# Zeros by a select on POOL in place of a mask matmul on PE, in two attention stages of a decoder

## The chip, the core and the metric

The kernel runs on one core of one Trainium2 chip. Its time is device microseconds of one launch, the median of three runs. The engines are called PE (TensorE, matmuls; PEld is its weight load), ACT (ScalarE), DVE (VectorE), POOL (GpSimd) and SP (SyncE, which only issues transfers here).

## The reference

A batch of 32 sequences of 128 tokens with 128 features goes through two decoder layers. Each adds to x, after a layernorm, a self-attention, a cross-attention over a given context and a mixture of experts. The first layer's attentions are a fixed-point one and a cross-attention with a length mask. The second layer has the two that the change touches:

```python
# local attention (16 heads of 8): causal inside chunks of CS = 64 tokens
mask = jnp.triu(jnp.ones((CS, CS), dtype=bool), k=1)
attn = jnp.where(mask, jnp.float32(-65000.0), attn)
attn = jax.nn.softmax(attn, axis=-1)
out_local = jnp.einsum('bhcqk,bhckd->bhcqd', attn, v)
...
# second cross attention (rope on q and k): padding, and causal over all 128 tokens
scores = jnp.where(pad, scores, -jnp.inf)
scores = jnp.where(causal, scores, -jnp.inf)
attn = jax.nn.softmax(scores, axis=-1)
out = jnp.einsum('bhnm,bmhd->bnhd', attn, v).reshape(b, s, d)
```

The local attention also adds a gated mean of the values of the chunk before.

## The kernel before

The kernel runs its six parts one after the other, each as a block of five instruction streams, one for each engine, that meet by semaphores. The function `attention` is called three times: `cross0` (no causal mask), `local` and `cross1`. A tile is one sequence of 128 tokens (t = 0 to 31); four tiles make a group (g = 0 to 7), for which the projections of q, k and v are made at once, with the queries and keys split into three bf16 parts that go through DRAM to the row layout of the scores.

For each tile the 16 heads are taken in four quads of four heads. `scores` (L735, L738) makes the scores with queries on partitions, for the row maxima: DVE reduces each quad over its keys (`maxima`, L936). `scores_t` makes the transposed scores, keys on partitions: L754 lays down the mask for the whole bank of 512 columns (identity times a constant), L757 adds the four heads' products, L759 subtracts the maxima. ACT takes exponentials of a quad (`exps`, L847) into eT, one of two buffers of 128 x 16 x 128 f32. `av` (L773) multiplies them with the values, with a column of ones for the denominators. `take_o` (L853, ACT) copies the result, `out_turn` (L782, PE) turns it, DVE divides (L956, L962), in the local stage POOL adds the far part (`far_mix`, L1061), `out_back` (L787, PE) turns it back, ACT copies (L858), `out_proj` (L791, PE) projects, and DVE adds it to x. `max_turn` (L744) transposes the maxima of the next tile.

The order on each engine is written out by hand: `unrolled` walks over steps n, and in each step calls each stage with tile n - lag, in the order of the list. Lags: XT 2, QM 3, KM 4, VM 5, FA 6, SN 10 (scores), ST 11 (scores_t, exps), AV 12, OR 13 (the output). `of_group` lets a stage act only for the first tile of a group. So a group's stages fall on steps by n modulo 4. POOL's list before has, for the local stage, far_mix; far_up and far_value; rest2 and low of q; rest2 and low of k; rest1 of q; rest1 of k (L1031, L1035, L1039); and the rstd of the layernorm (L180, L183). The second cross stage has the sum of the rotation (`rotated`, L1027) in place of the three far parts. ACT makes the high part of q and of k (L822) at the end of its step. PE's list:

```python
unrolled([(OR, out_turn),
          (SN, lambda t: scores(t, 0)), (ST, lambda t: scores_t(t, 0)),
          (SN, lambda t: scores(t, 1)), (ST, lambda t: scores_t(t, 1)),
          (SN, lambda t: scores(t, 2)), (OR, out_back), (ST, lambda t: scores_t(t, 2)),
          (SN, lambda t: scores(t, 3)), (OR, out_proj), (ST, lambda t: scores_t(t, 3)),
          (AV, lambda t: av(t, 0)), (AV, lambda t: av(t, 1)), (SN, max_turn),
```

Of the kernel before, what the change touches and what calls it, by code (L numbers as in the profile page):

```python
# [16 lines left out]
ALU = mybir.AluOpType  # L17
# [3 lines left out]
B, S, D = 32, 128, 128  # L21
# [27 lines left out]
CS = 64  # L49
# [10 lines left out]
def need(eng, sem, value):  # L60

    if isinstance(value, int) and value <= 0:
        return
    eng.wait_ge(sem, value)
# [471 lines left out]
def unrolled(stages):  # L536

    lags = max(lag for lag, _ in stages)
    for n in range(B + lags):
        for lag, stage in stages:  # L540
            if 0 <= n - lag < B:
                stage(n - lag)


def of_group(stage):

    def at(t):
        if t % GB == 0:
            stage(t // GB)
    return at  # L550


def attention(nc, ios, common, kind, w, loaded):
# [6 lines left out]
    x_sb, ident, ident_b = common["x"], common["ident"], common["ident_b"]  # L560
    scr_q, scr_k, scr_m = common["scr_q"], common["scr_k"], common["scr_m"]
    cross, rope, masked = kind != "local", kind == "cross1", kind != "cross0"
    rows = XROWS if cross else KROWS
    scale = float(HD) ** -0.5
    with ExitStack() as ctx:
# [26 lines left out]
        eT = [sc.sb(f"eT{i}", [128, H, S], F32) for i in range(2)]  # L592
# [25 lines left out]
        s = Signals(sc)  # L618

        XT, QM, KM, VM, FA, SN, ST, AV, OR = 2, 3, 4, 5, 6, 10, 11, 12, 13  # L620
# [10 lines left out]
        with nc.Block() as block:  # L631
# [45 lines left out]
            def _(pe):  # L677
# [68 lines left out]
                def scores_t(t, c):  # L746

                    j, p = t % GB, (t // GB) % 2
                    if c == 0:
                        pe.wait_ge(s["mt_taken"], t + 1)  # L750
                    need(pe, s["exp_done"], 4 * t + c - 1)
                    bank, at = st_ps[c % 2], slice(j * S, (j + 1) * S)
                    if masked:
                        nc.tensor.matmul(bank[:], ident_b[:], common[kind + "_mask_t"][:].unsqueeze(1).to_broadcast([128, 4, S]),  # L754
                                         start=True, stop=False)
                    for h in range(4):
                        nc.tensor.matmul(bank[:, h, :], kT[p][0:rows, 4 * c + h, at], qT[p][0:rows, 4 * c + h, at],  # L757
                                         start=not masked, stop=False)
                        m = nc.tensor.matmul(bank[:, h, :], common["pick"][:, 4 * c + h, :], mT[t % 2][:],  # L759
                                             start=False, stop=(not masked or h == 3))  # L760
                    m.then_inc(s["st_done"], 1)

                def av(t, half):

                    g, j = t // GB, t % GB
                    pe.wait_ge(s["exp_done"], 4 * t + 2 * half + 2)
                    if half == 0:
                        pe.wait_ge(s["v_taken"], g + 1)
                        need(pe, s["o_taken"], t)
                    for e in range(2):  # L770
                        for i in range(4):
                            n = 4 * half + i
                            m = nc.tensor.matmul(o_ps[VW * i:VW * (i + 1), half, :], vp[:, g % VB, j, n, VW * e:VW * (e + 1)],  # L773
                                                 eT[t % 2][:, 2 * n + e, :], start=(e == 0), stop=(e == 1))
                    if half == 1:
                        m.then_inc(s["av_done"], 1)
# [17 lines left out]
                if cross:  # L794
                    pe.wait_ge(s["ones_in"], 32)
# [6 lines that stand above are left out]
                          (XT, of_group(ln_turn)), (QM, of_group(queries)), (KM, of_group(keys)), (VM, of_group(values))]  # L802
                         + ([(VM, of_group(far_dots)), (FA, of_group(cum_values))] if kind == "local" else []))
# [216 lines left out]
            @block.gpsimd  # L1020
            def _(pool):
                def ln_rstd(g):
                    ln.rstd(pool, g)

                def rotated(x, g):
                    pool.wait_ge(s["taken_" + x], g + 1)
                    nc.gpsimd.tensor_tensor(full[x][:], tc[:], ts[:], ALU.add).then_inc(s["sum_" + x], 1)  # L1027

                def rest1(x, g):
                    pool.wait_ge(s["hi_" + x], g + 1)  # L1030
                    nc.gpsimd.tensor_tensor(r1[x][:], full[x][:], parts[x][:, 0, :], ALU.subtract).then_inc(s["r1_" + x], 1)  # L1031

                def rest2(x, g):
                    pool.wait_ge(s["mid_" + x], g + 1)
                    nc.gpsimd.tensor_tensor(r2[x][:], r1[x][:], parts[x][:, 1, :], ALU.subtract).then_inc(s["r2_" + x], 1)  # L1035

                def low(x, g):
                    pool.wait_ge(s["r2_" + x], g + 1)
                    nc.gpsimd.tensor_copy(parts[x][:, 2, :], r2[x][:]).then_inc(s["lo_" + x], 1)  # L1039

                def far_up(g):

                    pool.wait_ge(s["ez_done"], g + 1)
                    need(pool, s["gate_done"], g)
                    nc.gpsimd.tensor_scalar(ez2[:], ez[:], 2.0, 2.0, ALU.mult, ALU.add).then_inc(s["ez_up"], 1)

                def far_value(g):
                    pool.wait_ge(s["gate_done"], g + 1)
                    pool.wait_ge(s["cm_taken"], g + 1)
                    need(pool, s["far_mix"], GB * (g - VB + 1))  # L1050
                    nc.gpsimd.tensor_tensor(far[g % VB][:].rearrange("p (n e) -> p n e", e=HD),
                                            cm[:].rearrange("p (n e) -> p n e", e=HD),
                                            gate[:].unsqueeze(2).to_broadcast([128, GB * H, HD]), ALU.mult)\
                        .then_inc(s["far_done"], 1)

                def far_mix(t):
                    g, j = t // GB, t % GB
                    pool.wait_ge(s["norm_done"], t + 1)
                    pool.wait_ge(s["far_done"], g + 1)
                    need(pool, s["or_done"], t)  # L1060
                    nc.gpsimd.tensor_tensor(oh[:], on[:], far[g % VB][:, j * D:(j + 1) * D], ALU.add).then_inc(s["far_mix"], 1)  # L1061

                ln.preset(pool)
                nc.gpsimd.memset(nmp[:], 0.0).then_inc(s["preset"], 1)
                for i in range(VB):
                    nc.gpsimd.memset(vp[:, i], 0.0).then_inc(s["preset"], 1)
                pool.wait_ge(s["preset"], 1 + VB)
                if not rope:
                    for e in range(2):
                        nc.gpsimd.memset(vp[:, :, :, :, 48 * e + HD], 1.0).then_inc(s["preset"], 1)  # L1070
                sums = [] if not rope else [(QM + 1, of_group(lambda g: rotated("q", g))), (KM + 1, of_group(lambda g: rotated("k", g)))]
                distant = [] if kind != "local" else [(VM + 1, of_group(far_up)), (FA + 1, of_group(far_value))]
                unrolled(([(OR, far_mix)] if kind == "local" else []) + sums + distant
                         + [(QM + 2, of_group(lambda g: rest2("q", g))), (QM + 2, of_group(lambda g: low("q", g))),
                            (KM + 2, of_group(lambda g: rest2("k", g))), (KM + 2, of_group(lambda g: low("k", g))),
                            (QM + 1, of_group(lambda g: rest1("q", g))), (KM + 1, of_group(lambda g: rest1("k", g))),
                            (0, of_group(ln_rstd))])


def bf16_parts(value):  # L1080
# [786 lines left out]
```

## Time and profile before

| | |
|---|---|
| three runs | 2076.28, 2078.75, 2078.82 us; median 2078.75 |
| profiled execution | 2074.02 us, its span 2072.2 us |
| mean granted clock of PE | 0.935 |
| busy share of the span | PE 87%, PEld 66%, DVE 54%, ACT 52%, POOL 31% |
| first transposed quad to its last exponential | local 1322 to 1560 us of the span, second cross 1622 to 1885 us, roughly |

In a row of a timeline the first number is the start in us from the span's start, the second the time in us; then engine, line, operation, what is written and read, and in brackets how long the engine stood idle before it and for what. A matmul's listed time includes its way through the array, so that consecutive ones overlap; POOL's spans are rough. In a row of stretches each engine has its busy us and its count of instructions.

### The profile page before, as it was taken

What the parts mean: (1) busy time and instruction counts of PE and PEld (TensorE: products, weight loads), DVE (VectorE), ACT (ScalarE), POOL (GpSimd) and SP (SyncE); (2) the same over time, 40 slices, a digit from 0 to 9 for tenths busy, and PEclk for the clock granted to TensorE, in tenths of its full rate; (3) what the DMA queues carried; (4) which work ended last, traced back from release to release, by engine and by line L of the source; (5) the groups of instructions that cost most, each with busy time, mean ns of one, the idle gap of its engine ahead of it and who ended that gap; (6) DMA issues with size and microseconds to landing.
All of it is one profiled execution on the core that took longest, in us unless ns stands there. A gap on an engine that the chain in (4) does not pass through costs nothing. (4 is left out here: it accounts for less than half of the span.)

```text
span 2072.2 us, 46774 instructions
## 1 busy us (share of the span) xinstructions
PE 1797.3 (87%) x16918; PEld 1371.9 (66%) x16918; DVE 1117.7 (54%) x3110; ACT 1075.3 (52%) x2831; POOL 646.0 (31%) x789
## 2 busy tenths in 40 slices
PE   5999999999389988999999996799994699998177
PEld 3677777776277775777777774578772476776177
DVE  4788888877467652222222223466554567665134
ACT  4999999999155553333333332355541344443022
POOL 2666666666422200000000002323313323211545
PEclk9999999999689999999999998799996799997589
DMA  6000000000355520000000002444321443423131
GB/s 205 2 2 2 0 0 0 0 1 1 80 141 132 135 58 1 1 1 1 0 0 0 0 1 93 119 116 101 93 55 45 110 116 88 121 65 113 70 104 54
DMA packets 50197, 115.31 MB, mean 56 GB/s; under 512 B 8232, under 2 KB 41042, under 8 KB 45918
## 3 DMA queue, kind: packets, MB, share of 16 engines
q1 hardware_dynamic: 47210, 106.65, 19.4%
q0 software_dynamic: 2816, 6.37, 0.9%
q8 instruction: 109, 1.79, 0.4%
q14 instruction: 62, 0.51, 0.1%
HBM read 82.38 MB, written 31.13 MB: 55 GB/s over the span
## 5 line engine op out<-in xcount | busy, mean ns | idle before, releaser
L1217 ACT ACTIVATE top_hT<-top_h_ps,L_ffn_b_sb 128x512 f32<-128x512 f32 x256 | 173.6, 687 | 223.6 <-PE top_h_ps L1155 223.1
L1164 PEld LDWEIGHTS top_y_ps<-down_sb,top_hT 128*128 128x128 f32 x2048 | 238.6, 192 | 30.1 <-issue 29.9
L847 ACT ACTIVATE cross_eT<-cross_st_ps 128x512 f32<-128x512 f32 x256 | 153.8, 602 | 192.8 <-PE cross_st_ps L759 191.3
L936 DVE TENSOR_REDUCE cross_nm<-cross_sn_ps 128x4 f32<-128x512 f32 x256 | 171.3, 685 | 131.4 <-PE cross_sn_ps L738 131.0
L1164 PE MATMUL top_y_ps<-down_sb,top_hT 128*128 128x128 f32 x2048 | 238.8, 275 | 0.0
L1155 PE MATMUL top_h_ps<-top_xT,up_sb 128*128 128x512 f32 x512 | 232.4, 597 | 0.0
L1326 DVE SCALAR_TENSOR_TENSOR top_acc<-top_y_ps,top_wt,top_acc 128x128 f32<-128x128 f32 x224 | 63.0, 344 | 310.5 <-PE top_y_ps L1164 310.5
L511 POOL TENSOR_TENSOR a_tw<-a_ex,a_rec 128x512 f32<-128x512 f32 x128 | 142.5, 1134 | 128.6 <-DVE a_rec L458 128.6
L422 DVE SCALAR_TENSOR_TENSOR a_qkv_i<-a_sg,a_qkv_ps 128x512 int32<-128x512 bf16 x192 | 125.0, 678 | 82.7 <-ACT a_sg L352 82.7
L1155 PEld LDWEIGHTS top_h_ps<-top_xT,up_sb 128*128 128x128 f32 x512 | 93.1, 192 | 93.5 <-issue 93.2
L376 ACT ACTIVATE a_ex<-a_dc 128x128 f32<-128x128 f32 x512 | 150.0, 297 | 1.3 <-DVE a_dc L446 1.1
L757 PE MATMUL cross_st_ps<-cross_qT,cross_kT 75*128 75x128 bf16 x1024 | 148.5, 222 | 0.2
L274 PE MATMUL a_qkv_ps<-a_xT,L_attn_w_qkv_sb 128*128 128x512 f32 x256 | 133.1, 624 | 17.9 <-DVE a_qkv_i L422 11.3
L759 PE MATMUL cross_st_ps<-cross_mT,c_pick_sb 128*128 128x128 bf16 x1024 | 148.4, 222 | 0.0
L847 ACT ACTIVATE local_eT<-local_st_ps 128x512 f32<-128x512 f32 x128 | 76.8, 600 | 102.8 <-PE local_st_ps L759 101.5
L936 DVE TENSOR_REDUCE local_nm<-local_sn_ps 128x4 f32<-128x512 f32 x128 | 87.3, 686 | 76.4 <-PE local_sn_ps L738 76.0
L738 PE MATMUL cross_sn_ps<-cross_kT,cross_qT 75*128 75x128 bf16 x1024 | 102.9, 224 | 25.1 <-DMA cross_kT<-scr_m 15.9
L759 PEld LDWEIGHTS cross_st_ps<-cross_mT,c_pick_sb 128*128 128x128 bf16 x1024 | 101.9, 99 | 16.2 <-issue 0.3
L180 POOL TENSOR_SCALAR top_ln_ve<-top_ln_mv 128x4 f32<-128x4 f32 x8 | 1.5, 194 | 354.1 <-DVE top_ln_mv L173 354.1
L352 ACT ACTIVATE a_sg<-a_qkv_ps 128x512 bf16<-128x512 f32 x192 | 107.0, 590 | 5.8 <-PE a_qkv_ps L274 3.9
L738 PEld LDWEIGHTS cross_sn_ps<-cross_kT,cross_qT 75*128 75x128 bf16 x1024 | 77.0, 101 | 44.6 <-DMA cross_kT<-scr_m 16.1
L757 PEld LDWEIGHTS cross_st_ps<-cross_qT,cross_kT 75*128 75x128 bf16 x1024 | 103.5, 101 | 1.2 <-ACT cross_eT L847 0.5
(293 smaller groups left out, 4115.2 us busy)
## 6 DMA issues: line engine op xcount, KB each, us to landing
cross_qT<-scr_q SPq DMA_DIRECT2D x48, 384.0 KB
local_qT<-scr_q SPq DMA_DIRECT2D x24, 384.0 KB
cross_kT<-scr_k SPq DMA_DIRECT2D x32, 256.0 KB
scr_q<-cross_parts_q SPq DMA_DIRECT2D x16, 384.0 KB, 3.6
scr_k<-cross_parts_k SPq DMA_DIRECT2D x16, 384.0 KB, 7.5
cross_kT<-scr_k SPq DMA_DIRECT2D x16, 384.0 KB
scr_x<-top_blank SPq DMA_DIRECT2D x10, 520.0 KB, 7.4
top_xs<-scr_x SPq DMA_DIRECT2D x10, 520.0 KB, 3.7
```

What stands on the lines that cost most here:

```text
L274: m = nc.tensor.matmul(bank[:], wqkv[:, j * H * HD0 + hp * 128:j * H * HD0 + (hp + 1) * 128], xT[:], start=True, stop=True)
L376: m = nc.scalar.activation(ex[hp % 2][:, h2, cols], dc[:, h2, cols], ACT.Exp, scale=1.0 / FX, accum_out=sm[:, 4 * h2 + a:4 * h2 + a + 1])
L422: nc.vector.scalar_tensor_tensor(qkv_i[j][:], sg[j][:], -0.5, qkv_ps[(3 * hp + j) % 2][:], ALU.mult, ALU.add).then_inc(qkv_int, 1)
L511: nc.gpsimd.tensor_tensor(tw[:, h2, :].rearrange("p (a m) -> p a m", a=4), ex[p][:, h2, :].rearrange("p (a m) -> p a m", a=4), rec[p][:, 4 ...
L738: m = nc.tensor.matmul(bank[:, h, :], qT[p][0:rows, 4 * c + h, at], kT[p][0:rows, 4 * c + h, at], start=not masked, stop=(not masked or h ...
L757: nc.tensor.matmul(bank[:, h, :], kT[p][0:rows, 4 * c + h, at], qT[p][0:rows, 4 * c + h, at], start=not masked, stop=False)
L759: m = nc.tensor.matmul(bank[:, h, :], common["pick"][:, 4 * c + h, :], mT[t % 2][:], start=False, stop=(not masked or h == 3))
L847: nc.scalar.activation(eT[t % 2][:, 4 * c:4 * c + 4, :], st_ps[c % 2][:], ACT.Exp, scale=scale)\
L936: nc.vector.tensor_reduce(nm[:, 4 * c:4 * c + 4], sn_ps[c % 2][:], AX.X, ALU.max, negate=True)\
L1155: nc.tensor.matmul(h_ps[c][:], w["up"][:, e, c * 128:(c + 1) * 128], xT[:], start=True, stop=True)\
L1164: m = nc.tensor.matmul(y_ps[e % 2][:, b, :], hT[e % 2][:, c, b * S:(b + 1) * S], w["down"][:, e, c, :], start=(c == 0), stop=(c == FC - 1))
L1217: h = nc.scalar.activation(hT[e % 2][:, c, :], h_ps[c][:], ACT.Relu, bias=w["up_bias"][:, e, c:c + 1])
```

## The change

The mask matmul of the transposed scores (L754) is left out in the two masked stages; the scores for the maxima keep theirs (L735). Each head's two products now start and stop on their own. The exponentials of pairs that the mask would have excluded are thus no zeros. POOL writes the zeros instead, quad by quad, when ACT has done the quad: a select in place over eT that keeps key m and query n where n - m >= 0 and fills 0 elsewhere; in the local stage ahead of it a memset of keys 0 to 63 for queries 64 to 127. `av` waits for POOL's `kept` instead of ACT's `exp_done`. The four new stages, lag ST, stand at the end of POOL's list. DMA transfers are the same.

```diff
                     bank, at = st_ps[c % 2], slice(j * S, (j + 1) * S)
-                    if masked:
-                        nc.tensor.matmul(bank[:], ident_b[:], common[kind + "_mask_t"][:].unsqueeze(1).to_broadcast([128, 4, S]),
-                                         start=True, stop=False)
                     for h in range(4):
                         nc.tensor.matmul(bank[:, h, :], kT[p][0:rows, 4 * c + h, at], qT[p][0:rows, 4 * c + h, at],
-                                         start=not masked, stop=False)
+                                         start=True, stop=False)
                         m = nc.tensor.matmul(bank[:, h, :], common["pick"][:, 4 * c + h, :], mT[t % 2][:],
-                                             start=False, stop=(not masked or h == 3))
+                                             start=False, stop=True)
...
-                    pe.wait_ge(s["exp_done"], 4 * t + 2 * half + 2)
+                    pe.wait_ge(s["kept" if masked else "exp_done"], 4 * t + 2 * half + 2)
...
+                def keep_causal(t, c):
+
+                    heads = slice(4 * c, 4 * c + 4)
+                    pool.wait_ge(s["exp_done"], 4 * t + c + 1)
+                    if kind == "local":
+                        nc.gpsimd.memset(eT[t % 2][0:CS, heads, CS:S], 0.0).then_inc(s["across"], 1)
+                        pool.wait_ge(s["across"], 4 * t + c + 1)
+                    nc.gpsimd.affine_select(eT[t % 2][:, heads, :], eT[t % 2][:, heads, :], pattern=[[0, 4], [1, S]],
+                                            compare_op=ALU.is_ge, fill=0.0, base=0, channel_multiplier=-1).then_inc(s["kept"], 1)
...
-                            (0, of_group(ln_rstd))])
+                            (0, of_group(ln_rstd))]
+                         + ([(ST, lambda t, c=c: keep_causal(t, c)) for c in range(4)] if masked else []))
```

## Rows read from the trace of the kernel before

**Rows 1.** Busy time by stretch: local, second cross, end of first cross stage.
```profile
1400.00:1420.00 20.00, 20.00 (x276) 16.31 (x275) 11.49 (x32) 10.49 (x27) 6.49 (x9) 1.00 0.36 101
1700.00:1720.00 20.00, 18.87 (x243) 13.42 (x240) 14.18 (x42) 8.55 (x19) 6.63 (x7) 1.00 0.45 101
740.00:760.00 20.00, 16.52 (x238) 14.59 (x236) 9.75 (x27) 8.32 (x20) 0.00 (x0) 0.83 0.28 64
```

**Rows 2.** Timeline of PE, local stage: a mask matmul and the next matmul.
```profile
1420.86 0.38 PE L754 MATMUL local_st_ps<-c_local_mask_t_sb,c_ident_b_sb 128*128 128x512 bf16 x1
1421.08 0.22 PE L757 MATMUL local_st_ps<-local_qT,local_kT 72*128 72x128 bf16 x1
```

**Rows 3.** Timeline of PE, local stage: out_back in five successive steps.
```profile
1423.11 0.28 PE L787 MATMUL local_m_ps<-c_ident_sb,local_oh 128*128 128x128 f32 x1
...
1430.70 0.33 PE L787 MATMUL local_m_ps<-c_ident_sb,local_oh 128*128 128x128 f32 x1
...
1439.07 0.28 PE L787 MATMUL local_m_ps<-c_ident_sb,local_oh 128*128 128x128 f32 x1
...
1446.89 0.28 PE L787 MATMUL local_m_ps<-c_ident_sb,local_oh 128*128 128x128 f32 x1
...
1454.29 0.28 PE L787 MATMUL local_m_ps<-c_ident_sb,local_oh 128*128 128x128 f32 x1
```

**Rows 4.** Timeline of POOL, local stage, over the same steps.
```profile
1422.32 0.45 POOL L1061 TENSOR_TENSOR local_oh<-local_on,local_far 128x128 f32<-128x128 f32 x1 [5.22 <-DVE local_on L962]
1427.69 1.15 POOL L1031 TENSOR_TENSOR local_r_q<-local_full_q,local_parts_q 128x512 f32<-128x512 f32 x1 [4.91 <-ACT local_parts_q L822]
1428.92 0.19 POOL L180 TENSOR_SCALAR local_ln_ve<-local_ln_mv 128x4 f32<-128x4 f32 x1
...
1430.19 0.46 POOL L1061 TENSOR_TENSOR local_oh<-local_on,local_far 128x128 f32<-128x128 f32 x1
...
1435.35 1.15 POOL L1031 TENSOR_TENSOR local_r_k<-local_full_k,local_parts_k 128x512 f32<-128x512 f32 x1 [2.73 <-ACT local_parts_k L822]
...
1441.00 0.61 POOL L1039 CAST local_parts_k<-local_r_k 128x512 bf16<-128x512 f32 x1
...
1447.21 1.07 POOL L1051 TENSOR_TENSOR local_far<-local_cm,local_gate 128x512 f32<-128x512 f32 x1 [0.67 <-PE local_m_ps L787]
```

**Rows 5.** Lines of POOL, whole span: passes over 128x512, and a memset.
```profile
L511 POOL TENSOR_TENSOR a_tw<-a_ex,a_rec 128x512 f32<-128x512 f32 x128 | 142.5, 1134 | 128.6 <-DVE a_rec L458 128.6
L529 POOL TENSOR_SCALAR a_af<-a_ai 128x512 f32<-128x512 int32 x128 | 82.5, 645 | 10.5
...
L1027 POOL TENSOR_TENSOR cross_full_q<-cross_tc,cross_ts 128x512 f32<-128x512 f32 x8 | 10.4, 1296 | 114.8 <-DVE cross_ts L915 114.8
...
L1039 POOL CAST cross_parts_k<-cross_r_k 128x512 bf16<-128x512 f32 x16 | 9.8, 610 | 1.0
...
L1620 POOL MEMSET top_blank<- 128x260 f32 x1 | 0.3, 314 | 67.7 <-POOLq L631 67.7
```

**Rows 6.** Timeline of ACT: take_o of successive tiles without group work, both stages.
```profile
1540.48 0.37 ACT L853 COPY local_o_sb<-local_o_ps 128x256 f32<-128x256 f32 x1 [0.44 <-PE local_o_ps L773]
1547.54 0.37 ACT L853 COPY local_o_sb<-local_o_ps 128x256 f32<-128x256 f32 x1 [0.44 <-PE local_o_ps L773]
...
1851.56 0.37 ACT L853 COPY cross_o_sb<-cross_o_ps 128x256 f32<-128x256 f32 x1 [0.44 <-PE cross_o_ps L773]
1858.62 0.37 ACT L853 COPY cross_o_sb<-cross_o_ps 128x256 f32<-128x256 f32 x1 [0.44 <-PE cross_o_ps L773]
```

**Rows 7.** Timelines of POOL, PE and SP in the second cross stage.
```profile
1713.50 1.02 POOL L183 TENSOR_TENSOR cross_ln_rs<-cross_ln_ve,cross_ln_power 128x4 f32<-128x4 f32 x1
...
1718.32 1.08 PE L773 MATMUL cross_o_ps<-cross_eT,cross_vp 128*32 128x128 f32 x32
...
1725.91 0.39 PE L735 MATMUL cross_sn_ps<-c_cross_mask_sb,c_ident_b_sb 128*128 128x512 bf16 x1 [0.79 <-DVE cross_nm L936]
...
1727.56 2.25 SPq L646 DMA_DIRECT2D cross_qT<-scr_q  x3
```

## The prediction, made before the changed kernel ran

> **What bounds the kernel now.** I read the views in this order: busy time by stretch, to see what fills the two masked stages; the timeline of TensorE (PE), for what one mask matmul occupies; the timelines of PE and GpSimd (POOL) over one group of four tiles, for what POOL does when; the grouped lines of POOL, for prices. In the local stage PE is busy 20.00 of 20 us and POOL 6.49; in the second cross stage PE 18.87, POOL 6.63 [rows 1]. So the masked stages are set by PE, and POOL looks two thirds free. But busy time is no occupancy: the mask matmul is listed with 0.38 us, and the next matmul starts 0.22 us after it [rows 2]. What counts is the start distance. POOL's free time is no free time either, for POOL takes its work in a written order: in it some instruction often waits for an input made late in a step, and all that is written behind it waits too.
>
> **What is removed.** One 512-column matmul for each quad of heads: 32 tiles x 4 = 128 in each stage, 0.215 us each by start distance, so 0.86 us a tile, at most 55 us over both stages. Not all of it arrives. Call the four kinds of steps 0 to 3, by the step number modulo 4. Within a step PE meets out_turn, the quads, out_back after the third score quad, then out_proj, av, max_turn. In the local stage out_back needs far_mix of the same tile: it ends at 1422.77 and out_back starts at 1423.11 [rows 3, 4], so of the 0.43 us saved ahead of out_back some 0.26 is left, then 0.215 for each of the two quads behind it: 0.7 us a tile. A tile without group work takes 7.06 us in both stages [rows 6]; locally it would take 6.35. In the second cross stage out_back needs only VectorE (DVE); there the tail gives 0.8 a tile (three quads in full, the fourth mostly hidden behind DVE's max_parts). In group steps DVE's extra work already holds PE: 0.79 us before one score quad [rows 7], more than three quads save, so that kind gives nothing; I take 0.65 for the kind without it and 0.4 for the two with rotations, 1.5 us per four tiles (bounds 0 and 3.4). Cross total: 6 groups x 1.5 + 8 tiles x 0.8 = 15 us.
>
> **What is added, and its price.** 256 selects over 128x512 f32 on POOL, and in the local stage 128 memsets of 64x256 with a wait between memset and select. The memset: 0.31 us, by the memset of 260 elements [rows 5]; a hand-over on POOL costs about 0.08 (1428.84 to 1428.92 [rows 4]); so 0.48 us with two of them. The select is in no row. Passes of the same shape give the bounds: a one-input cast takes 0.61, a one-input arithmetic pass 0.645, two-input passes 1.13, 1.15 and 1.30 [rows 4, 5]. The select reads one tensor but also has to form an index and compare it, so I put k = 0.9 us, midway between the one-input 0.645 and the two-input 1.15, and keep 0.61 and 1.30. A local quad costs POOL k' = k + 0.48 = 1.38 us, a tile 5.5 us; a cross tile 3.6.
>
> The Trainium skill ("GPSIMD Engine Reference", section 7, Performance pitfalls for Q7 kernels) says that a compare-and-select body runs at 2.03 cycles an element, or 1.03 when unrolled by two. [...] No row of this trace shows a select.
>
> **Where it queues.** The new selects stand last in POOL's list: behind far_mix, the rests and casts of q and k, and the layernorm's rstd, all of the same step; and the next step's far_mix stands behind them. Count from out_back to out_back; before, the five starts 1423.11, 1430.70, 1439.07, 1446.89, 1454.29 [rows 3] give 7.59, 8.37, 7.82, 7.40 us.
> Kind 0: POOL waits for the high part of q, which ScalarE (ACT) makes at the end of its step, then does rest1 and rstd, and is free at 1430.19, 7.08 after out_back [rows 4]; 6.86 with the last quad's saving. Only then can the selects of a tile start whose exponentials were there long before. Then 4k', and far_mix with its hand-over (1430.19 to 1430.70: 0.51): 7.37 + 4k' = 12.89, so +5.30.
> Kind 1: rest1 of k starts 4.65 after out_back (1435.35), 4.43 with the saving; its end plus a hand-over is 5.64, and 5.64 + 4k' + 0.51 = 11.67: +3.30.
> Kind 2: low of k ends at 1441.61, 2.54 after out_back: 3.11 + 4k' = 8.63: +0.81.
> Kind 3: far_value ends at 1448.28: 1.96 + 4k' = 7.48: +0.08.
> Together +9.5 us a group, where the saving alone would be -2.8. Six groups overlap the selects: +57, less 1.4 as the last has no rstd. In the tail POOL's cycle is 4k' + 0.6 = 6.1 us, under PE's 6.35, so 7 tiles save 4.9. At the drain the last selects stand bare, +2. Local: +53 us.
> In the second cross stage nothing on PE waits for POOL before av at the end of the following step. In kind 0 POOL is free at 1714.52; four selects, back to back, end near 1718.2; av started at 1718.32 [rows 7], would be reached 0.65 sooner, and needs the last two selects only for its second half, about 0.43 later: 0.1 us x 6. So -14.5. The q parts are cast about 2 us later there, but SP sends the q rows only 8 us after they are written, at 1727.56 [rows 7], when the old tile lets go of the buffer; that hides it. Without that cover it would be 2 us a group, 12 in all. DVE, ACT and the transfers have no new work.
> One more term: in 20 us at the end of the first cross stage PE idled 3.5 us, and their mean granted clock was 0.83 [rows 1]: 6.8 us at the 1.2 GHz level, if the rest ran at 2.4. That costs between 0 and (6.8 - 3.5)/2 = 1.7 us a long wait; I take 0.9 for one in each of six groups: +5.
>
> **The sum.** +53 - 14.5 + 5 = +43 us. The profiled execution took 2074.0, which would become 2117; the median of before lies 4.7 above it, so for the timed runs 2122. With k = 0.61 and no clock loss: 6 x 5.2 - 1.4 - 4.9 + 1 = +26 local, with cross -15, +11: 2085 from the profiled time. With k = 1.30: six groups of 15.9 less 1.4, a tail of +4.5 and the drain's +3 make +101 local; cross falls to -5, as av waits 1.7 a group; with 10 for the clock +106, 2185.
>
> **The rivals.** (1) Faster: the select is short. In POOL's order it turns at k = 0.42 us: kinds 0 and 1 lose 8k' - 2.4 and kinds 2 and 3 then save 0.7 each, so the local loss, 6(8k' - 3.8) - 5, equals the cross gain. At 0.3 it gives 2073. If far_mix were never held, the saving lands whole: -22 local, -15 cross, 2042. For it: POOL's busy share. Against: no full-size pass in the trace is under 0.61, and the two late starts of kinds 0 and 1 are there at any price. (2) The select costs more than any pass of its shape, say 2 us: then POOL is the bound nearly everywhere. A local group grows by 27 us, its tail tile by 3.5; a cross group, taken as long as a local one (31.2 us), has 10.3 of POOL's old work (a third [rows 1]) and 33.3 of selects, so grows by 12, its tail tile by 1.3: about +190 and +84, 2353. Against it: one input and a regular pattern. For it: POOL's pow takes 1 us on 4 elements (the 1.02 us before 1430.19 is one), so not all of its operations go at a pass's pace. (3) The removed matmul gives nothing, because the chain from out_proj through DVE to max_turn sets the step: then the same stalls without the 15 and the 5, 2142; within the range.
>
> **How the numbers follow.** Held far_mix with k between 0.61 and 1.30, rival 3 included: 0.79; rival 1: 0.08 faster and 0.04 about even; rival 2: 0.09. The time is that of the likeliest, 2122; the range its bounds, 2085 to 2185, which leaves out the first two rivals. A measurement of this kernel tells no change from one of less than about 0.2%. Faster 0.08, same 0.04, slower 0.88.
>
> **What would show it.** The line of the local out_back with POOL as releaser, 12 long waits of 3 to 6 us; the select's mean near 0.9; the group's out_back distances near 12.9, 11.7, 8.6, 7.5; local tail tiles near 6.35 and cross ones near 6.3. It is wrong if the select is outside 0.61 to 1.30, if POOL's hand-overs are far from 0.08, or if PE waits elsewhere, at av above all.

## The result, and the profile after

Four runs of the changed kernel gave a median of **2120.89 us** (2115.69 to 2128.55), beside 2077.52 us (2074.91 to 2078.82) for the kernel before on the same chip: a ratio of **1.0213, 95% interval 1.0179 to 1.0248**, slower. The profiled execution took 2118.85 us with a span of 2117.1 us; before it was 2074.02 us and 2072.2 us.

Below, "the local stage" runs from the first copy of its inputs by ACT to the last out_proj of PE, and "the cross stage" from there to the first row of the part that follows. The local stage grew from 287.4 to 326.1 us (+38.7), the second cross stage from 328.7 to 333.6 (+4.9), and 1.2 us lies elsewhere. So the cross stage, which was forecast to gain 14.5 us, gained nothing, and the local stage lost less than forecast.

The grouped lines of POOL in the kernel after, by shape, give the price of what was added (columns as in [rows 5]).
```profile
L1029 POOL TENSOR_SCALAR_AFFINE_SELECT local_eT<-local_eT 128x512 f32<-128x512 f32 x128 | 81.5, 637 | 9.1
L1029 POOL TENSOR_SCALAR_AFFINE_SELECT cross_eT<-cross_eT 128x512 f32<-128x512 f32 x128 | 78.9, 634 | 74.9 <-ACT cross_eT L844 74.8
L1027 POOL MEMSET local_eT<- 64x256 f32 x128 | 39.4, 308 | 0.0
```
A select costs 0.64 us, close to the one-input arithmetic pass (0.645 in [rows 5]) and not midway to the two-input ones. The Trainium skill ("GPSIMD Engine Reference", section 7, Performance pitfalls for Q7 kernels) has two rates for a compare-and-select body, 2.03 and 1.03 cycles an element. With the 1.2 GHz that the same page of the Trainium skill states, 512 elements take, as an estimate, 0.87 or 0.44 us. The trace rules out the slower rate, as the listed 0.64 us lies below its 0.87; what makes up the 0.20 us above the faster one, no run here separates.

The same kind of step as in [rows 4], on the timeline of POOL in the kernel after, local stage:
```profile
1413.70 1.15 POOL L1038 TENSOR_TENSOR local_r_q<-local_full_q,local_parts_q 128x512 f32<-128x512 f32 x1 [4.31 <-ACT local_parts_q L819]
...
1416.20 0.30 POOL L1027 MEMSET local_eT<- 64x256 f32 x1
1416.58 0.65 POOL L1029 TENSOR_SCALAR_AFFINE_SELECT local_eT<-local_eT 128x512 f32<-128x512 f32 x1
1417.16 0.30 POOL L1027 MEMSET local_eT<- 64x256 f32 x1
1417.54 0.63 POOL L1029 TENSOR_SCALAR_AFFINE_SELECT local_eT<-local_eT 128x512 f32<-128x512 f32 x1
...
1420.04 0.45 POOL L1068 TENSOR_TENSOR local_oh<-local_on,local_far 128x128 f32<-128x128 f32 x1
```
POOL idles 4.31 us for the high part of q while the selects stand behind it, though ACT has done the last of their exponentials by 1412.06; then it runs four quads at 0.96 us each (1416.58 to 1417.54), and only then far_mix, which PE wants. This is the order that the prediction described. Its effect on PE is on PE's timeline, to be held against [rows 3]: out_back in five successive steps, and two of the tail.
```profile
1409.45 0.33 PE L784 MATMUL local_m_ps<-c_ident_sb,local_oh 128*128 128x128 f32 x1
1420.55 0.33 PE L784 MATMUL local_m_ps<-c_ident_sb,local_oh 128*128 128x128 f32 x1 [4.18 <-POOL local_oh L1068]
1431.74 0.33 PE L784 MATMUL local_m_ps<-c_ident_sb,local_oh 128*128 128x128 f32 x1 [2.00 <-POOL local_oh L1068]
1439.97 0.33 PE L784 MATMUL local_m_ps<-c_ident_sb,local_oh 128*128 128x128 f32 x1
1447.30 0.33 PE L784 MATMUL local_m_ps<-c_ident_sb,local_oh 128*128 128x128 f32 x1
...
1565.70 0.33 PE L784 MATMUL local_m_ps<-c_ident_sb,local_oh 128*128 128x128 f32 x1
1572.10 0.33 PE L784 MATMUL local_m_ps<-c_ident_sb,local_oh 128*128 128x128 f32 x1
```
The distances are 11.10, 11.19, 8.23 and 7.33 us, 37.85 a group beside 31.18 before, and 6.40 in the tail. In other groups the second distance reaches 12.08.

What the prediction did not have shows on DVE. Here are its timeline and POOL's, first in the local stage, then in the cross stage, kernel after.
```profile
1434.21 0.72 DVE L939 CAST local_nmp<-local_nm 128x16 bf16<-128x16 f32 x1
...
1736.50 0.61 DVE L939 CAST cross_nmp<-cross_nm 128x16 bf16<-128x16 f32 x1
```
```profile
1434.02 0.64 POOL L1029 TENSOR_SCALAR_AFFINE_SELECT local_eT<-local_eT 128x512 f32<-128x512 f32 x1
1434.60 0.30 POOL L1027 MEMSET local_eT<- 64x256 f32 x1
...
1736.45 0.63 POOL L1029 TENSOR_SCALAR_AFFINE_SELECT cross_eT<-cross_eT 128x512 f32<-128x512 f32 x1 [0.73 <-ACT cross_eT L844]
```
A cast of 16 columns takes 0.175 us when nothing disturbs it. The one at 1434.21 begins under a select and ends at 1434.93, when the memset behind that select ends (1434.90); the one at 1736.50 ends at 1737.11, the select at 1737.08. Of the 32 casts of L939 in the cross stage 19 are longer than 0.27 us, and 18 of these end 0.03 us after a select does. DVE's instruction is listed as running, but it stands until POOL's is done. These casts prepare the row maxima that max_turn on PE waits for. Over the cross stage, the grouped lines of DVE before and after, first the residual, which stands ahead of the last quad's maxima on DVE:
```profile
L972 DVE TENSOR_TENSOR x_sb<-x_sb,cross_ybo 128x128 f32<-128x128 f32 x32 | 11.8, 368 | 1.1
...
L942 DVE CAST cross_nmp<-cross_nm 128x16 bf16<-128x16 f32 x32 | 5.6, 175 | 1.1
```
```profile
L969 DVE TENSOR_TENSOR x_sb<-x_sb,cross_ybo 128x128 f32<-128x128 f32 x32 | 17.0, 532 | 1.1
...
L939 DVE CAST cross_nmp<-cross_nm 128x16 bf16<-128x16 f32 x32 | 9.9, 310 | 1.1
```

Finally busy time by stretch, kernel after: the local stage, the cross stage, and the 6.30 us that follow PE's wait of 4.18 us (columns as in [rows 1]). Under it the same of the kernel before; its last line is the stretch of the same work as the one of 6.30 us.
```profile
1283.00:1609.10 326.10, 258.89 (x3163) 206.65 (x3164) 161.59 (x430) 139.20 (x312) 192.84 (x366) 0.87 0.32 79
1609.10:1942.70 333.60, 245.45 (x3106) 187.90 (x3105) 218.41 (x593) 121.97 (x264) 161.68 (x219) 0.89 0.35 86
...
1420.55:1426.85 6.30, 6.30 (x73) 5.52 (x74) 2.43 (x9) 2.52 (x6) 2.21 (x3) 0.73 0.18 64
```
```profile
1282.10:1569.50 287.40, 262.43 (x3291) 203.74 (x3292) 154.46 (x430) 136.57 (x312) 79.82 (x110) 0.93 0.36 89
1569.50:1898.20 328.70, 270.12 (x3234) 197.36 (x3233) 204.24 (x592) 125.31 (x264) 84.04 (x91) 0.90 0.35 88
...
1430.70:1435.90 5.20, 5.20 (x75) 4.49 (x76) 3.84 (x12) 2.92 (x8) 2.32 (x3) 1.00 0.23 79
```
The work that took 5.20 us at a granted clock of 1.00 takes 6.30 at 0.73 behind the wait, with two mask matmuls fewer.

### The profile page after: what moved, and what is told of

It is laid out like the page before. It is cut to its first block and busy times, and to the rows that moved or that the text cites. A ratio compares the mean times of both kernels' runs of the same rounds, so it can differ in the third digit from the quotient of the medians.

```text
span 2117.1 us, 46650 instructions
## 1 busy us (share of the span) xinstructions
PE 1770.5 (84%) x16662; PEld 1366.3 (65%) x16662; DVE 1138.9 (54%) x3110; ACT 1073.9 (51%) x2831; POOL 836.6 (40%) x1173
## 5 line engine op out<-in xcount | busy, mean ns | idle before, releaser
L754 PE MATMUL cross_st_ps<-cross_qT,cross_kT 75*128 75x128 bf16 x1024 | 150.3, 224 | 0.2
L1029 POOL TENSOR_SCALAR_AFFINE_SELECT cross_eT<-cross_eT 128x512 f32<-128x512 f32 x128 | 78.9, 634 | 74.9 <-ACT cross_eT L844 74.8
L754 PEld LDWEIGHTS cross_st_ps<-cross_qT,cross_kT 75*128 75x128 bf16 x1024 | 104.5, 102 | 0.6 <-ACT cross_eT L844 0.6
```

## The experiments

Two theories stood at the start. **Queue**: the loss is POOL's written order, far_mix behind the late selects; where far_mix doesn't wait, the change gains. **Contention**: selects also hold other engines, wherever they stand. Rivals were that the removed matmul is worth nothing and that av waits for POOL; for the second, no wait of PE's av for POOL stands in the cross stage of the kernel after. The stage lengths, and the medians against the kernel before on the same chip:

| kernel | local us | cross us | median us | ratio (95%) |
|---|---|---|---|---|
| before | 287.4 | 328.7 | 2077.52 | |
| after | 326.1 | 333.6 | 2120.89 | 1.0213 (1.0179 to 1.0248) |
| e1 matmul removed, no selects | 272.8 | 313.1 | 2046.43 | 0.9853 (0.9821 to 0.9884) |
| e2 before + cross selects on a spare buffer | 288.2 | 338.8 | 2089.74 | 1.0059 (1.0040 to 1.0077) |
| e3 selects right behind far_mix | 285.3 | 359.5 | 2101.90 | 1.0111 (1.0074 to 1.0148) |
| e4 far_mix on DVE | 285.0 | 337.2 | 2084.15 | 1.0031 (1.0015 to 1.0047) |
| e5 no local memset | 309.3 | 334.1 | 2103.97 | 1.0136 (1.0101 to 1.0171) |
| e6 local mask inside pick | 273.2 | 329.2 | 2065.04 | 0.9934 (0.9913 to 0.9956) |
| e7 e2 with memsets | 288.6 | 328.1 | 2079.29 | 1.0008 (0.9991 to 1.0025) |
| e8 after, cross selects as memsets | 328.3 | 320.1 | 2112.52 | 1.0157 (1.0128 to 1.0185) |

A stage's length is that of one profiled execution. The cross stage, which e4 and e5 leave as it is in the kernel after, took 337.2 and 334.1 us there beside 333.6, so a difference of less than 4 us between two stages may be chance.

**e1, the removal alone.** What is the matmul worth?
```
-  pe.wait_ge(s["kept" if masked else "exp_done"], 4 * t + 2 * half + 2)
+  pe.wait_ge(s["exp_done"], 4 * t + 2 * half + 2)
-  + ([(ST, lambda t, c=c: keep_causal(t, c)) for c in range(4)] if masked else [])
```


> The mask matmul of the transposed scores is left out and nothing takes its place: no select, no memset, av waits for the exponentials (the causal zeros are left out, so the attention is unmasked in its numerators). It measures the saving on PE alone. The prediction's own sums give -22 us in the local stage and -15 in the second cross stage, about 2041 us. If the second cross stage's loss in the changed kernel (+5 us there where -14.5 was forecast) comes from selects that hold up VectorE, the -15 must show here in full. Rival: the saving on PE was sized too large because VectorE's chain to max_turn sets the step; then the cross stage gains 5 us or less.

Cross 328.7 to 313.1: -15.6, as forecast. Local 287.4 to 272.8: -14.6, where -22 was forecast. The removal is worth 30 us, so the rival that it gives nothing falls. Where the local saving fell short is on PE's timeline of this kernel, the first and the last of five successive out_backs:
```profile
1396.72 0.33 PE L784 MATMUL local_m_ps<-c_ident_sb,local_oh 128*128 128x128 f32 x1 [0.36 <-POOL local_oh L1068]
...
1426.46 0.33 PE L784 MATMUL local_m_ps<-c_ident_sb,local_oh 128*128 128x128 f32 x1 [0.36 <-POOL local_oh L1068]
```
29.74 us instead of 31.18: 1.4 a group of four tiles, not 2.8.

This kernel is also the base for what the selects cost. Its busy time by stretch (local, cross) and PE's waits for DVE's maxima in the cross stage:
```profile
1283.20:1556.00 272.80, 243.53 (x3164) 193.35 (x3164) 153.16 (x430) 137.52 (x312) 79.90 (x110) 0.93 0.37 94
1556.00:1869.10 313.10, 237.39 (x3106) 182.97 (x3105) 203.35 (x592) 122.25 (x264) 84.22 (x91) 0.92 0.36 92
```
```profile
PE cross_sn_ps L744 <- DVE cross_nmp L943: 18.3, 31, 1.4
PE cross_sn_ps L735 <- DVE cross_nm L933: 16.3, 19, 1.3
```
The kernel after has the same matmuls. Its waits (cross stage, then local stage):
```profile
PE cross_sn_ps L744 <- DVE cross_nmp L943: 26.3, 29, 1.5
PE cross_sn_ps L735 <- DVE cross_nm L933: 21.7, 19, 2.1
...
PE local_m_ps L784 <- POOL local_oh L1068: 37.3, 15, 4.3
```
In the cross stage the two waits for DVE rise from 34.6 to 48.0 us. PE idles 12.4 us more (88.15 against 75.71, span less busy) and its listed busy time for the same matmuls is 8.1 us longer, the granted clock being 0.89 instead of 0.92: together the 20.5 us by which the kernel after exceeds e1 in this stage. The second part is the less certain: e4, with the same code there, has 252.4 us of busy time at 0.87, 7 more than after.

**e2, contention alone.** The kernel before, with 128 selects in the cross stage at the change's place in POOL's list, over a buffer that only POOL uses; PE waits for none of them.
```
+  def select_spare(t, c):
+      pool.wait_ge(s["exp_done"], 4 * t + c + 1)
...
+      nc.gpsimd.affine_select(spare, spare, pattern=[[0, 4], [1, S]], ...)
+  + ([(ST, lambda t, c=c: select_spare(t, c)) for c in range(4)] if rope else [])
```


> The kernel before, masks on PE and all, with four selects a tile added on POOL in the second cross stage alone, at the place where the change has them, but over a tile that POOL alone uses; av does not wait for them. If selects hold up VectorE's instructions that touch only SBUF, the cross stage grows by about 20 us (-15 forecast against +5 measured), to some 2098 us, and the lines for the residual, the casts of the maxima and the copies of keep take longer. If the loss is the wait of av for POOL, nobody waits here and the stage grows by 0 to 3 us. The local stage must stay at 287 us.

The stage grew by 10.1 us and the kernel by 0.59%: selects that nobody waits for cost time, but half of what was expected. PE's idle time rose as much as with the change, from 58.6 to 70.3 us (its waits for the maxima from 17.8 to 31.0). The other part did not come: its listed busy time fell by 1.6 us at a granted clock of 0.91 instead of 0.90, where from e1 to after it rose by 8.1. Its DVE lines, cross stage:
```profile
L972 DVE TENSOR_TENSOR x_sb<-x_sb,cross_ybo 128x128 f32<-128x128 f32 x32 | 14.2, 444 | 1.1
...
L942 DVE CAST cross_nmp<-cross_nm 128x16 bf16<-128x16 f32 x32 | 12.5, 390 | 1.1
L944 DVE TENSOR_TENSOR cross_nr<-cross_nm,cross_nmp 128x16 f32<-128x16 f32 x32 | 7.5, 233 | 1.1
```

**e3, the selects moved.**
```
   unrolled(([(OR, far_mix)] if kind == "local" else [])
+           + ([(ST, lambda t, c=c: keep_causal(t, c)) for c in range(4)] if masked else []) + sums + distant
...
-           + ([(ST, lambda t, c=c: keep_causal(t, c)) for c in range(4)] if masked else [])
```


> The changed kernel with the four selects moved in POOL's list: right behind far_mix, ahead of the sums, the rests and the rstd of the same step. Nothing else differs. If the local loss is far_mix standing behind selects that start late, the 4 us and 2 us waits of out_back go, and the local stage falls from 326 us to 275 to 290; the cross stage stays near 334. Total about 2075. Rival: POOL is simply too full in the local stage (3.8 us of selects and memsets a tile on top of 2.6), so the order does not matter: then it stays above 310 us.

Local 285.3: 40.8 us shorter than after, as the queue theory had it. Cross 359.5, 26 us longer than after, where about after's length was expected. The selects now run when DVE makes the maxima, and POOL's own sums and rests come right behind the last select. DVE's lines of this kernel, cross stage, PE's wait for them, and POOL beside DVE on the timeline:
```profile
L941 DVE TENSOR_TENSOR cross_nr<-cross_nm,cross_nmp 128x16 f32<-128x16 f32 x32 | 22.3, 697 | 1.1
L939 DVE CAST cross_nmp<-cross_nm 128x16 bf16<-128x16 f32 x32 | 14.9, 467 | 1.1
...
L943 DVE CAST cross_nmp<-cross_nr 128x16 bf16<-128x16 f32 x32 | 11.9, 373 | 1.1
```
```profile
PE cross_sn_ps L744 <- DVE cross_nmp L943: 49.4, 32, 2.8
```
```profile
1702.99 1.15 POOL L1042 TENSOR_TENSOR cross_r_k<-cross_r_k,cross_parts_k 128x512 f32<-128x512 f32 x1
1703.09 1.09 DVE L941 TENSOR_TENSOR cross_nr<-cross_nm,cross_nmp 128x16 f32<-128x16 f32 x1
```
The three take 1.54 us a tile instead of 0.53, and the wait rises from 18.3 (e1) to 49.4. The first cast ends with a select in 29 of the 32 tiles. The subtraction does not: all 17 long ones end, as this one does, with a two-input pass of POOL that is in the kernel before too and that the selects have moved here. A better place in the queue was a worse place for the port.

**e4, far_mix off POOL's list.** DVE does it, behind normalise; the selects stay last on POOL.
```
-  unrolled(([(OR, far_mix)] if kind == "local" else []) + sums + distant
+  unrolled(sums + distant
...
+  + ([(OR, far_mix)] if kind == "local" else []) + takes        (on DVE)
```


> The changed kernel with far_mix of the local stage given to VectorE; POOL's list is otherwise the same. The queue theory: out_back waits for no POOL work any more, the local stage falls to 275 to 290 us (the PE saving of 22 less what VectorE loses to the selects and to its 0.3 us more a tile). Rival: the wait only moves on to av, which needs the same late selects: then the local stage stays above 305 us. The cross stage stays near 334 us. Total by the queue theory about 2072.

Local 285.0, inside the expectation: 41 us of the local stage hung on far_mix's place in POOL's order. It is still 12.2 us above e1's 272.8. PE's waits in this stage:
```profile
PE local_sn_ps L744 <- DVE local_nmp L943: 13.4, 19, 1.4
...
PE local_sn_ps L735 <- DVE local_nm L933: 6.4, 12, 1.0
```
In e1 the first was 2.3 us and the second 0.3: what is left is again DVE in the main, though far_mix on DVE has a share in it that was not separated, and PE's av waits 1.9 us for POOL.

**e5, half of the added POOL time.** The memset and its hand-over go (the zeros across the two chunks are left out).
```
-  if kind == "local":
-      nc.gpsimd.memset(eT[t % 2][0:CS, heads, CS:S], 0.0).then_inc(s["across"], 1)
-      pool.wait_ge(s["across"], 4 * t + c + 1)
```


> The changed kernel without the memsets of the local stage (so keys of the first chunk stay in for queries of the second: that part of the mask is left out). It takes 0.375 us off each local quad's work on POOL, 1.5 us a tile. If far_mix stands behind all four selects of a tile in kinds 0 and 1, the out_back distances of these two shrink by 1.5 us each, twelve times: -18 us, and a little more from the clock, so the local stage falls from 326 to about 306 us. Rival: POOL's work is not what holds the stage; then it falls by less than 6 us. The cross stage stays near 334 us.

Local 309.3: 16.8 us less than after, by the queue's arithmetic 18. Two of its out_backs on PE's timeline, which answer to the waits of 4.18 and 2.00 us:
```profile
1416.78 0.47 PE L784 MATMUL local_m_ps<-c_ident_sb,local_oh 128*128 128x128 f32 x1 [2.72 <-POOL local_oh L1065]
1427.39 0.33 PE L784 MATMUL local_m_ps<-c_ident_sb,local_oh 128*128 128x128 f32 x1 [0.18 <-POOL local_oh L1065]
```

**e6, another way to lose the matmul.** In the kernel before, the pick matmul multiplies 128 rows of which 96 are zero. The local mask fits into 65 of them: the spare columns of the maxima's tile hold constants, copied once by POOL, and no instruction is added to the loop. The cross stage keeps its matmul.
```
+  laid = kind == "cross1"
-  if masked:
+  if laid:
       nc.tensor.matmul(bank[:], ident_b[:], common[kind + "_mask_t"]...)
...
+  for j in range(CS - 1):
+      pick[MPARTS * H + j, :, :] = (token % CS > j)[None, :]
+      own_row[token % CS == j, j] = NEG_CAUSAL
```


> The kernel before with the local transposed mask carried by matmuls that run anyway: the pick matmul (L759 there) has 128 rows, of which the maxima use 32; 65 of the idle rows now carry the chunk-causal mask (0/1 rows on one side, the large negative constant in the transposed maxima on the other, set once). The local mask matmul is gone, POOL has no select; the second cross stage keeps its mask matmul. No engine gets work in its place. Both theories expect the saving that the run without selects showed in the local stage, -14.6 us: local 273 us, cross 329, total about 2063, ratio 0.993. If the saving were eaten by something other than POOL's work, the stage would stay above 283 us.

Local 273.2, e1's length to 0.4 us, and 0.66% faster than before: the gain of the removal with nothing on POOL. It beats both kernels.

**e7, writes instead of selects.** e2 with a memset of the same shape.
```
-  nc.gpsimd.affine_select(spare, spare, pattern=[[0, 4], [1, S]], ...)
+  nc.gpsimd.memset(spare, 0.0)...
```


> As the run with the spare selects in the second cross stage, but each select replaced by a memset of the same 128x512 tile: POOL only writes. If VectorE is held up for the whole time of any POOL instruction, the casts of the maxima (one SBUF input) and the residual (two SBUF inputs) both get longer as with selects, and the stage grows by some 8 us over 328.7. If POOL's reading is what holds instructions with two inputs, the residual and the difference of the maxima stay at 0.37 and 0.175 us while the casts still grow. If POOL's place in time is all that matters, not the port, nothing differs from the run with selects.

No growth (328.1; ratio 1.0008), with 67.5 us of memsets on POOL beside 81.8 of selects in e2. DVE's lines, cross stage:
```profile
L972 DVE TENSOR_TENSOR x_sb<-x_sb,cross_ybo 128x128 f32<-128x128 f32 x32 | 10.1, 314 | 1.1
...
L942 DVE CAST cross_nmp<-cross_nm 128x16 bf16<-128x16 f32 x32 | 7.4, 232 | 1.1
L944 DVE TENSOR_TENSOR cross_nr<-cross_nm,cross_nmp 128x16 f32<-128x16 f32 x32 | 6.1, 189 | 1.1
```
No memset holds a two-input instruction (314 and 189 ns; the three long ones end with other work of POOL). Ten of the casts of L942 are longer than 0.27 us, five of them until the end of a memset (232 ns on average).

**e8, the same in the change.** The cross selects become memsets of POOL's own buffer; the local stage is as after. (The cross mask is left out.)
```
+  if rope:
...
+      nc.gpsimd.memset(r2["k"][:], 0.0).then_inc(s["kept"], 1)
+      return
   nc.gpsimd.affine_select(eT[t % 2][:, heads, :], ...)
```


> The changed kernel, except that in the second cross stage POOL's work for a quad is a memset of a 128x512 tile of its own (0.53 us against the select's 0.63), at the same place in the list, after the same wait for the exponentials, and av waits for it as for the select (the causal zeros of that stage are left out). If the cross stage loses its saving to selects that read SBUF and so hold VectorE's instructions, the stage falls from 333.6 us to some 316 to 320, near the 313.1 that it takes with no POOL work at all. If it loses it to av's wait for POOL, or to POOL's sums and rests standing behind the selects, those waits are still here and it stays above 328 us. The local stage stays at 326 us. Total by the first theory about 2103.

Cross 320.1, the upper end of what was expected: 13.5 of the 20.5 us that the selects cost there go when POOL's instruction no longer reads SBUF. Of the other 7 us half is idle time of PE (79.2 against 75.7 us in e1; its two waits for the maxima are 40.6 here, 34.6 in e1) and half is listed busy time (240.9 against 237.4). DVE's lines show that the casts are still held, and the two-input one is not:
```profile
L939 DVE CAST cross_nmp<-cross_nm 128x16 bf16<-128x16 f32 x32 | 10.3, 322 | 1.1
...
L941 DVE TENSOR_TENSOR cross_nr<-cross_nm,cross_nmp 128x16 f32<-128x16 f32 x32 | 5.6, 175 | 1.1
```
A memset is also shorter than a select (0.524 against 0.634 us), and its share in the 13.5 was not separated.

The Trainium skill ("SBUF — State Buffer", section SBUF: two separate sides) describes a pair of ports that DVE and GpSimd share as an exclusive lock, held for a whole instruction: a DVE instruction with two SBUF inputs meets it only against a GpSimd one that reads SBUF, one in a two-port mode against any. The traces agree: the six long subtractions of e2 (all 32: 233 ns on average) end with a select and the 17 of e3 (all 32: 697) with a two-input pass of POOL, while none in e7 and e8 (189 and 175) is held by a memset; casts were held by both. That the casts run in a two-port mode no trace here shows.

## Why the prediction came out, and where it missed

The time was forecast at 2122 and came at 2120.89. That it came so close is luck: the terms did not come out as their sum did, and large misses cancelled. The selects' cost is after against e1, the removal's is e1 against before:

| term | forecast us | measured us |
|---|---|---|
| local, matmul removed (32 x 0.7) | -22 | -14.6 |
| local, PE idle behind the selects (53 + 22) | +75 | +37.9 |
| local, PE's clock | +5 | +15.4 |
| cross, matmul removed | -15 | -15.6 |
| cross, behind the selects | +0.6 | +20.5 |
| elsewhere | 0 | +1.2 |
| sum | +43 | +44.8 |

- **The mechanism in the local stage held.** The line of out_back has POOL as its releaser, the 12 long waits fall in kinds 0 and 1, and e3, e4 and e5 move it as the queue's arithmetic says. The waits, forecast at 3 to 6 us, were 4.18 and 2.00.
- **The price k = 0.9 was mis-sized**: 0.64 us listed, 0.58 by start distance (1416.58 to 1417.16), and 0.96 a quad with memset against 1.38 forecast. Put into the prediction's own formulas, 0.96 gives kind 0 11.2 us (measured 11.10), kind 1 10.0 (11.19), and kinds 2 and 3 fall to what PE needs, 7.1 and 6.7 (8.23 and 7.33): +3.8 a group, +17 in the local stage, and with the forecast cross gain and clock term +8 in all, 2086 us. With the right price alone the forecast would have been 35 us too low; the selects' cost through DVE and the clock, both put too low, made up for it.
- **"DVE, ACT and the transfers have no new work" was true and misled.** DVE has no new instruction, but its old ones stand while POOL's run. By e8, 13.5 of the 20.5 us that the selects cost the cross stage hang on POOL reading SBUF. In the local stage kinds 2 and 3 took 8.23 and 7.33 us beside 7.50 and 6.97 in e1, with waits of 1.00 and 0.50 us for the cast of L943. The prediction looked for PE waiting at av; PE waited at max_turn and for the maxima that free the scores' banks.
- **The clock term, 0.9 us for one wait in each of six groups, was too small.** The stretch behind one wait lost 1.1 us against before, 1.5 counting the two mask matmuls it no longer has, and two steps a group wait; over the stage the same matmuls are listed with 258.9 us at 0.87 against 243.5 at 0.93. In e3 and e4, with the selects in place but no wait of out_back above 1.2 us, they take 242.8 and 241.2 at 0.93: this loss goes with the long waits behind POOL's queue, not with DVE's. It also made kind 1 longer than its formula: PE's 6.30 us at 0.73 come before the high part of k, so rest1 of k starts 5.76 us after out_back (1426.31), not 4.43.
- **The local saving of 0.7 a tile** was right for the tail (6.40 us, forecast 6.35) and twice too large in group steps (1.4 a group). The cross saving was right as a sum (e1: 0.9 a group, forecast 1.5; 0.8 a tile in the tail, as forecast); in the tail the selects took 0.4 of it back (1888.63 to 1895.26 on PE's timeline, 6.63 us, 6.25 in e1, forecast 6.3).
- **The rivals.** Selects that never held far_mix were priced at 2042; e1, with no selects at all, ran 2046. With far_mix free but the selects in place (e4) it was 2084: the faster rival fails on the port even where it wins on the queue. A select of 2 us and a matmul worth nothing both fall.

That POOL can hold DVE could be read before the change. In the kernel before, six of the 32 residuals of the cross stage take 0.70 us, the undisturbed ones 0.29, and each of the six begins under a two-input pass of POOL and ends 0.15 us after it:
```profile
1717.47 1.15 POOL L1035 TENSOR_TENSOR cross_r_q<-cross_r_q,cross_parts_q 128x512 f32<-128x512 f32 x1
...
1718.07 0.70 DVE L972 TENSOR_TENSOR x_sb<-x_sb,cross_ybo 128x128 f32<-128x128 f32 x1
```

Still open: why the listed busy time of the cross stage rose by 8.1 us from e1 to after and not from before to e2, and why the local saving was halved in group steps.

## What to carry to other kernels

Work moved to an engine that the profile shows two thirds idle has two prices besides its own duration: what is written behind it on that engine, and what the other engines cannot do while it runs. For POOL and DVE, list which DVE instructions near the critical path work from SBUF alone (casts, two-input passes) and count, in a case like this one, up to one POOL instruction's length for each that can fall beside one; for the two-input ones only POOL's reading instructions held them here. If a mask must go, look first for room in an instruction that runs anyway, as the idle rows of a matmul.

## What the runs showed of the hardware

- A cast of 128x16 on DVE rose from 175 to 310 ns on average beside selects (467 in e3). A two-input subtraction of the same size rose from 175 to 233 beside selects (e2) and to 697 beside two-input passes of POOL (e3). The held ones end some 0.03 us after POOL's instruction.
- Memsets of 128x512 on POOL left two-input instructions of DVE at their length and held the casts (232 to 322 ns).
- An affine select over 128x512 f32 takes 0.64 us on POOL, as long as a plain one-input pass, and a memset of that shape 0.52.
